# Token features, the small network on them and the stores moved one step earlier in an eight-core ConvNet block

### What does this kernel compute?

```
def _L0_conv_ref(x, w1, ..., v3):          # bottleneck block, NHWC, C 128 -> 64 -> 64 -> 128
    h = relu(_bn(conv1x1(x, w1)))
    h = relu(_bn(conv3x3(h, w2, feature_group_count=32)))
    h = _bn(conv1x1(h, w3))
    return relu(h + x)

def _L0_ffn_ref(x_bd, Wa, ba, Ws, bs):     # per token of 128 channels
    # x_ge: for 2 positions of a token, two numbers 0..15, each the first of 16 channels above 0.5,
    #       and channels 45 and 46; all else 0
    m_add = (x[..., 0] > 0.5) & (x[..., 1] > 0.5)
    m_sub = (x[..., 0] > 0.5) & ~(x[..., 1] > 0.5) & (x[..., 2] > 0.5)
    # two networks of three layers of 40 units (Wa, ba and Ws, bs), one chosen by m_add or m_sub
    y = where(m_add, pipeline(x_ge, Wa, ba), where(m_sub, pipeline(x_ge, Ws, bs), x_ge))
    # two results rounded and clipped to 0..15, one carry
    out = x with 2 * one_hot(res_lo) added at channels 32.., 2 * one_hot(res_hi) at 36.., carry at 40
    return out

x = x + _L0_conv_ref(_ln_c(x), ...)        # x (32, 56, 56, 128) float32
t = _to_tokens(x)
t = t + _L0_ffn_ref(_ln_t(t), ...)         # _ln_*: layer norm over the 128 channels
return t as images
```

### What does the change do?

The network of a group, its output operations and its store come one step earlier on each engine (step - 8 becomes step - 7, and so on), and there is one step less in all. On VectorE all seven parts of a group's features stand directly behind the inverse that they need; before, parts 0 to 2 stood at the end of that step and parts 3 to 6 at the start of the next. ScalarE's base tiles move to the end of its list, GpSimd's two parts of a base stand together, and in the last four groups GpSimd does all seven base tiles where ScalarE had done five. Waits that name the other stage's group are shifted with it.

```diff
@@ -73,15 +73,15 @@
 ACT_TILES, ACT_FIRST, FIRST = 3, 2, 5
-BASE_TILES, LAST_TILES, LAST = 1, 5, 4
-LAST_FREE = 3
+BASE_TILES, LAST_TILES, LAST = 1, 0, 4
+LAST_FREE = 2
 WARM = 6
 KEEP_WARM = 5
-STEPS = GROUPS + 12
+STEPS = GROUPS + 11
 FILLED, DRAINS = 6, 14
@@ -311,10 +311,10 @@
                     elif step < DRAINS:
                         at(step, GROUPS, load)
                         at(step - 4, GROUPS, copy_rows)
-                        at(step - 11, GROUPS, store)
+                        at(step - 10, GROUPS, store)
                     else:
                         at(step - 4, GROUPS, copy_rows)
-                        at(step - 11, GROUPS, store)
+                        at(step - 10, GROUPS, store)
                 for v in range(RING):
                     sp.wait_ge(out_stored[v], 16 * PAIRS)
...
@@ -511,37 +511,37 @@
...
                     else:
-                        at(step - 8, GROUPS, features)
+                        at(step - 7, GROUPS, features)
                         at(step - 5, GROUPS, conv2, 0)
-                        at(step - 10, GROUPS, outputs)
-                        at(step - 9, GROUPS, layer1, 2)
-                        at(step - 8, GROUPS, layer0, 0)
+                        at(step - 9, GROUPS, outputs)
+                        at(step - 8, GROUPS, layer1, 2)
+                        at(step - 7, GROUPS, layer0, 0)
                         at(step - 5, GROUPS, conv2, 1)
                         at(step - 2, GROUPS, transpose)
                         at(step - 5, GROUPS, conv2, -1)
-                        at(step - 8, GROUPS, layer0, 1)
-                        at(step - 9, GROUPS, layer2)
-                        at(step - 8, GROUPS, layer1, 0)
+                        at(step - 7, GROUPS, layer0, 1)
+                        at(step - 8, GROUPS, layer2)
+                        at(step - 7, GROUPS, layer1, 0)
                         at(step - 5, GROUPS, conv3)
                         at(step - 2, GROUPS, conv1)
-                        at(step - 8, GROUPS, layer0, 2)
-                        at(step - 8, GROUPS, layer1, 1)
+                        at(step - 7, GROUPS, layer0, 2)
+                        at(step - 7, GROUPS, layer1, 1)
             @block.scalar
             def _(act):
@@ -663,38 +663,38 @@
...
                         at(step - 5, GROUPS, h2_out)
                     elif step < DRAINS:
                         at(step - 2, GROUPS, normalise_act, 0)
-                        at(step - 9, GROUPS, h1_out, 0)
+                        at(step - 8, GROUPS, h1_out, 0)
                         at(step - 2, GROUPS, normalise_act, 1)
-                        at(step - 8, GROUPS, ft_out)
+                        at(step - 7, GROUPS, ft_out)
                         at(step - 3, GROUPS, win_out, 0)
-                        at(step - 9, GROUPS, h1_out, 1)
+                        at(step - 8, GROUPS, h1_out, 1)
                         at(step - 3, GROUPS, win_out, 1)
-                        at(step - 8, GROUPS, h0_out, 0)
+                        at(step - 7, GROUPS, h0_out, 0)
                         at(step - 5, GROUPS, h2_out)
-                        at(step - 8, GROUPS, base_act, 0)
-                        at(step - 8, GROUPS, base_act, 1)
                         at(step - 2, GROUPS, zt_out)
                         at(step - 1, GROUPS + BEHIND, roots)
-                        at(step - 9, GROUPS, yt_out)
-                        at(step - 8, GROUPS, h0_out, 1)
-                        at(step - 8, GROUPS, h0_out, 2)
+                        at(step - 8, GROUPS, yt_out)
+                        at(step - 7, GROUPS, h0_out, 1)
+                        at(step - 7, GROUPS, h0_out, 2)
+                        at(step - 7, GROUPS, base_act, 0)
+                        at(step - 7, GROUPS, base_act, 1)
                     else:
                         at(step - 3, GROUPS, win_out, 0)
-                        at(step - 8, GROUPS, base_act, 0)
-                        at(step - 8, GROUPS, base_act, 1)
-                        at(step - 9, GROUPS, h1_out, 0)
-                        at(step - 8, GROUPS, ft_out)
+                        at(step - 8, GROUPS, h1_out, 0)
+                        at(step - 7, GROUPS, ft_out)
                         at(step - 2, GROUPS, normalise_act, 0)
                         at(step - 2, GROUPS, normalise_act, 1)
-                        at(step - 9, GROUPS, h1_out, 1)
-                        at(step - 8, GROUPS, h0_out, 0)
+                        at(step - 8, GROUPS, h1_out, 1)
+                        at(step - 7, GROUPS, h0_out, 0)
                         at(step - 3, GROUPS, win_out, 1)
                         at(step - 5, GROUPS, h2_out)
                         at(step - 2, GROUPS, zt_out)
                         at(step - 1, GROUPS + BEHIND, roots)
-                        at(step - 8, GROUPS, h0_out, 1)
-                        at(step - 9, GROUPS, yt_out)
-                        at(step - 8, GROUPS, h0_out, 2)
+                        at(step - 7, GROUPS, h0_out, 1)
+                        at(step - 8, GROUPS, yt_out)
+                        at(step - 7, GROUPS, h0_out, 2)
+                        at(step - 7, GROUPS, base_act, 0)
+                        at(step - 7, GROUPS, base_act, 1)
             @block.gpsimd
             def _(pool):
@@ -766,14 +766,14 @@
                         at(step, GROUPS + BEHIND, scales)
                         at(step, GROUPS, normalise)
                     elif step < DRAINS:
-                        at(step - 8, GROUPS, base_pool, 1)
                         at(step, GROUPS + BEHIND, scales)
                         at(step, GROUPS, normalise)
-                        at(step - 7, GROUPS, base_pool, 0)
+                        at(step - 6, GROUPS, base_pool, 0)
+                        at(step - 6, GROUPS, base_pool, 1)
                     else:
-                        at(step - 8, GROUPS, base_pool, 1)
+                        at(step - 6, GROUPS, base_pool, 0)
+                        at(step - 6, GROUPS, base_pool, 1)
                         at(step, GROUPS + BEHIND, scales)
-                        at(step - 7, GROUPS, base_pool, 0)
             @block.vector
             def _(dve):
@@ -1029,71 +1029,71 @@
...
                         at(step - 7, 1, split_layer0)
                         at(step - 3, GROUPS + BEHIND, inverse, 0)
-                        at(step - 12, GROUPS, post, 6)
+                        at(step - 11, GROUPS, post, 6)
+                        at(step - 3, GROUPS + BEHIND, inverse, 1)
+                        at(step - 11, GROUPS, post, 7)
+                        at(step - 3, GROUPS + BEHIND, inverse, 2)
+                        at(step - 11, GROUPS, post, 8)
+                        at(step - 3, GROUPS + BEHIND, inverse, 3)
...
                         at(step - 8, GROUPS, features, 0)
                         at(step - 8, GROUPS, features, 1)
                         at(step - 8, GROUPS, features, 2)
+                        at(step - 6, 1, split_conv3)
+                        at(step - 8, GROUPS, features, 3)
+                        at(step - 8, GROUPS, features, 4)
+                        at(step - 8, GROUPS, features, 5)
+                        at(step - 8, GROUPS, features, 6)
+                        at(step - 2, GROUPS, stats1, 3)
...
                     else:
-                        at(step - 9, GROUPS, features, 3)
                         at(step - 3, GROUPS + BEHIND, inverse, 0)
-                        at(step - 9, GROUPS, features, 4)
+                        at(step - 11, GROUPS, post, 5)
                         at(step - 3, GROUPS + BEHIND, inverse, 1)
-                        at(step - 9, GROUPS, features, 5)
+                        at(step - 11, GROUPS, post, 6)
                         at(step - 3, GROUPS + BEHIND, inverse, 2)
+                        at(step - 11, GROUPS, post, 7)
+                        at(step - 3, GROUPS + BEHIND, inverse, 3)
+                        at(step - 11, GROUPS, post, 8)
                         at(step - 2, GROUPS, stats1, 1)
-                        at(step - 9, GROUPS, features, 6)
-                        at(step - 3, GROUPS + BEHIND, inverse, 3)
-                        at(step - 12, GROUPS, post, 5)
-                        at(step - 12, GROUPS, post, 6)
-                        at(step - 7, GROUPS, residual, 0)
-                        at(step - 12, GROUPS, post, 7)
-                        at(step - 7, GROUPS, residual, 1)
-                        at(step - 12, GROUPS, post, 8)
-                        at(step - 11, GROUPS, post, 0)
                         at(step - 2, GROUPS, stats1, 2)
-                        at(step - 7, GROUPS, stats2, 0)
-                        at(step - 2, GROUPS, stats1, 3)
-                        at(step - 1, GROUPS, stats1, 0)
-                        at(step - 7, GROUPS, stats2, 1)
-                        at(step - 11, GROUPS, post, 1)
```

(65 more changed lines are left out.)

### What did one profiled run look like?

How to read it: one execution, slowest core, us unless ns; L and a number is a source line. 1 busy time by engine, 2 the same in 40 slices (tenths; PEclk the granted TensorE clock), 3 DMA queues, 4 the chain that set the end, 5 groups by cost and what they waited for, 6 DMA issues and landing times.

```text
span 181.4 us, 4385 instructions; the slowest of 8 cores (177.3 to 181.4 us)
## 1 busy us (share of the span) xinstructions
PE 158.5 (87%) x1410; PEld 90.6 (50%) x1410; DVE 144.7 (80%) x642; ACT 122.2 (67%) x257; POOL 85.4 (47%) x201
## 2 busy tenths in 40 slices
PE   7919559997999999999999999999999989679650
PEld 3325223453455564648465574656555656447530
DVE  0387695489898979797979989796999897999453
ACT  3036972658597969698796968697575585787720
POOL 8367634115314839192845829194719080325000
PEclk9996996999999999999999999999999999999995
DMA  5980562053231403134250402222041120102513
GB/s 114 255 288 5 132 173 53 0 153 87 69 122 36 134 18 93 53 117 140 101 158 2 153 4 101 55 99 56 5 146 47 57 102 3 74 30 101 202 52 152
DMA packets 6582, 16.98 MB, mean 94 GB/s; under 512 B 928, under 2 KB 2848, under 8 KB 6560
## 3 DMA queue, kind: packets, MB, share of 16 engines
q1 hardware_dynamic: 6416, 16.56, 28.9%
q10 hardware_dynamic: 144, 0.15, 0.4%
HBM read 7.13 MB, written 6.42 MB: 75 GB/s over the span
## 4 chain that ended last, share of the span: by engine, by line
PE 70%; ACT 14%; DMA 6%; issue 3%; DVE 3%; POOL 2%; SPq 0%; ACTq 0%; DVEq 0%; POOLq 0%
PE p L398 19%; PE pm L469 17%; PE p L415 12%; PE p L373 6%; PE ph L455 5%; PE p L486 4%; PE pt L356 4%; ACT o_sb L612 4%; DMA x_sb<-x_dram 4%; ACT h_sb L585 3%; ACT win L573 2%; DMA win<-win 2%; ACT h_sb L639 2%; ACT zt_sb L559 2%; PE ph L432 1%
## 5 line engine op out<-in xcount | busy, mean ns | idle before, releaser
L469 PE MATMUL pm<-h_sb,late_sb 123*126 123x256 f32 (+1 forms) x168 | 39.4, 358 | 5.7 <-ACT h_sb L639 5.7
L398 PE MATMUL p<-win,late_sb 128*32 128x448 f32 x336 | 40.1, 570 | 2.2 <-DMA win<-win 1.3
L729 POOL TENSOR_SCALAR rs_sb<-stats 128x14 f32<-128x14 f32 x19 | 4.5, 238 | 74.0 <-DVE rs_sb L896 74.0
L746 POOL TENSOR_SCALAR o_sb<-o_sb,rs_sb 128x128 f32<-128x128 f32 x68 | 36.6, 550 | 0.6 <-DVE feat L943 0.6
L631 ACT ACTIVATE h_sb<-ph 123x512 f32<-123x512 f32 (+1 forms) x39 | 20.3, 520 | 18.8 <-PE ph L455 18.6
L760 POOL TENSOR_SCALAR z_sb<-x_sb,rs_sb 128x128 f32<-128x128 f32 x60 | 30.2, 516 | 2.7 <-POOL rs_sb L733 2.7
L469 PEld LDWEIGHTS pm<-h_sb,late_sb 123*126 123x126 f32 x168 | 26.2, 189 | 10.0 <-ACT h_sb L639 6.7
L585 ACT ACTIVATE h_sb<-p,bn_bias,bn_scale 64x448 f32<-64x448 f32 x28 | 20.2, 721 | 11.1 <-PE p L398 10.5
L849 DVE BATCH_NORM_STATS2 stats<-x_sb 128x6 f32<-128x256 f32 x56 | 21.7, 410 | 5.9 <-DMA x_sb<-x_dram 5.9
L415 PE MATMUL p<-w_sb,h_sb 128*64 128x128 f32 x392 | 24.5, 276 | 1.1 <-ACT h_sb L585 0.9
L415 PEld LDWEIGHTS p<-w_sb,h_sb 128*64 128x64 f32 x392 | 21.1, 137 | 5.5 <-ACT h_sb L585 4.5
(11 more groups left out here) (93 smaller groups left out, 244.3 us busy)
## 6 DMA issues: line engine op xcount, KB each, us to landing
x_sb<-x_dram SPq DMA_DIRECT2D x14, 448.0 KB, 3.9
out_dram<-o_sb SPq DMA_DIRECT2D x14, 448.0 KB, 2.5
win<-win SPq DMA_DIRECT2D x24, 114.0 KB, 2.8
late_sb<-late_dram SPq DMA_DIRECT2D x1, 544.0 KB, 9.1
win<-win SPq DMA_DIRECT2D x4, 85.5 KB, 2.5
early_sb<-early_dram ACTq DMA_DIRECT2D x1, 145.0 KB, 6.5
```

Source lines behind the costliest of these rows:

```text
L398: last = nc.tensor.matmul(p2[32 * b:32 * b + 32, 0:NH].rearrange("p (k a) -> p k a", k=NK), v2_sb[:, h, dx + 1, HALF * o:HALF * o + HALF], ...
L469: last = nc.tensor.matmul(ph1[0:UNITS * U1, first:first + n], l1_sb[:, p], h0_sb[:, c, n * p:n * p + n], start=(p == 0), stop=(p == 1))
L746: last = nc.gpsimd.tensor_scalar(o_sb[:, v, j], o_sb[:, v, j], rs_sb[:, w, 2, NJ + j:NJ + j + 1], rs_sb[:, w, 1, NJ + j:NJ + j + 1], ALU.m ...
```

### What were the times without the change?

| | |
|---|---|
| time, median of 3 runs | 184.04 us (182.77 to 184.51) |
| the profiled execution: its own time | 183.22 us |
| span of its slowest core (5) | 181.4 us |
| TensorE busy | 158.5 us, 87% |
| VectorE busy | 144.7 us, 80% |
| ScalarE busy | 122.2 us, 67% |
| GpSimd busy | 85.4 us, 47% |
| chain that ended last, TensorE's share | 70% |
| granted TensorE clock of the cores | 0.958 to 0.977 |

### Did it help?

Run time went up by 5.8%.

| | before | after |
|---|---|---|
| time, median | 184.2 us (182.77 to 184.51) | 194.69 us (194.04 to 194.82) |
| ratio, with its 95% interval | | 1.0578 [1.0518, 1.0639] |
| span of the profiled core | 181.4 us | 193.0 us |
| TensorE busy | 158.5 us, 87% | 161.9 us, 84% |
| VectorE busy | 144.7 us, 80% | 146.7 us, 76% |

What follows compares the result with a forecast made beforehand. TensorE was taken to bound the kernel, with a loop that had slack. 22 us lost, 5.2 and 1.6 won, a third of the loss allowed for gaps: 8 to 15 us slower, 11 likeliest, so 195 us, range 186 to 202.

Steps and rivals of the forecast that it cites:

- 10.6 us in late steps: Loop through features, conv2, root, inverse and scales in drain steps: 7.9 + 2.7 = 10.6 us where a step took 8.5.
- 12.6 where z transposes and their copy lie in it: The same loop in steps where z transposes and their copy come between: 12.6 us where a step took 10.4.
- some 10.5 in steady ones: Steady steps, by the same sum: about 10.5 us instead of 10.2, so they lose little each.
- the sum: First to last features: seven steps of 10.5, two of 12.6, three of 10.6, one about 9.4: 140 us instead of 118.
- 5.2 us would be won at the start: At the start, the first group's feature transposes could begin near 44 instead of 49.2 us, winning 5.2 us.
- the last groups would win 1.6 us: On the final path, ScalarE loses its five late base tiles, winning about 1.6 us.
- up to a third of the 22 us: Allowance on the 22 us lost from first to last features: a third, for operations that slip into the gaps.
- the 11: Likeliest slowdown of the whole kernel, 11 us, within 8 to 15 us slower.
- The rival: Loop closes within the old step, by earlier roots or more VectorE slack: about 180 us; faster by over 1% given 0.1.

### Why was the prediction right?

The prediction was 195 us, in a range of 186 to 202; measured were 194.69, against 184.2 before.

**The main cause.** The change puts VectorE's whole feature pass, 2.6 us, directly behind the inverse, and so into a loop of waits that runs once a step: conv2 on TensorE, its output on ScalarE, the root behind that in ScalarE's list, inverse on VectorE, scales on GpSimd, features and then the residual on VectorE, and from there to the next thing TensorE waits for, ahead of the next conv2. With the loop cut at one place, the root put ahead of conv2's output, the changed kernel took 184.43 instead of 194.69 us. With about 1 us of extra VectorE work a step inside the loop it took 216.76, a part of which is a lower TensorE clock, with the same work outside the loop 197.31.

| | root behind conv2's output | root ahead of it |
|---|---|---|
| kernel before | 183.5 to 184.2 us | 187.2 us |
| VectorE's order alone | 196.0 us | 189.9 us |
| whole change | 194.7 us | 184.4 us |

The table tells two things more. It is the order on VectorE that costs: with it alone, and the network where it was, the kernel took 196.0 us, and moving the network forward on top of that, with the base tiles, makes no clear difference (ratios to the kernel before 1.0639 [1.0597, 1.068] and 1.0578 [1.0518, 1.0639]). With the order alone the loop closes at another place, though: the residual and the output operations stand behind the feature pass, and the z transposes on TensorE wait for them. Once the loop is open, the forward move with the base tiles is worth 189.9 - 184.4 = 5.5 us; up to 2.6 of that may be the early root's own price: with the root ahead of it in ScalarE's list conv2's output comes later in the first steps, and conv3 waits 4.9 us for it without the move and 2.3 with it. The early root alone only costs (187.2), so the recovery is not a gain that any kernel would have had.

**Step by step.** That the loop would have 10.6 us in late steps, 12.6 where z transposes and their copy lie in it, and some 10.5 in steady ones: right in mechanism, a little long. On core 5, whose clock stayed up to the last but one of these rows, the timeline of TensorE in the kernel after has (only the rows of L432, the feature transposes):

```profile
111.03 0.37 PE L432 MATMUL ph<-ident_bf,feat 128*96 128x128 bf16 x3 [1.31 <-DVE feat L974]
123.19 0.37 PE L432 MATMUL ph<-ident_bf,feat 128*96 128x128 bf16 x3 [1.57 <-DVE feat L974]
135.36 0.37 PE L432 MATMUL ph<-ident_bf,feat 128*96 128x128 bf16 x3 [1.57 <-DVE feat L974]
145.54 0.37 PE L432 MATMUL ph<-ident_bf,feat 128*96 128x128 bf16 x3 [1.53 <-DVE feat L974]
155.72 0.37 PE L432 MATMUL ph<-ident_bf,feat 128*96 128x128 bf16 x3 [1.53 <-DVE feat L974]
165.90 0.37 PE L432 MATMUL p<-ident_bf,feat 128*96 128x128 bf16 x3 [1.53 <-DVE feat L974]
174.84 0.56 PE L432 MATMUL p<-ident_bf,feat 128*96 128x128 bf16 x3 [1.98 <-DVE feat L974]
```

The intervals are 12.2, 12.2, 10.2, 10.2, 10.2 and 8.9 us. They are shorter by about 0.4 than forecast because the sum took the scales' end from rows in which other feature operations lay among the inverse: from the start of inverse to the end of the scales it was 2.3 us there (143.29 to 145.63) and is 1.8 now (155.06 to 156.90). The steady steps came closest to no loss: of the seven the first takes 9.8 us, four take 10.1 to 10.3 without a wait, and only the last two take 10.7.

From first to last features the sum said 140 us for 118 before. Core 5 needed 174.84 - 38.92 = 135.9 us, 18 more than an undisturbed core before (core 4, 118.05); the profiled core needed 139.1. Of the 18 us, 7.5 lie in the last two intervals, which take 10.2 and 8.9 us where the steps that held the network alone had taken 6.4 and 5.2.

That 5.2 us would be won at the start: right. From the first conv3 to the first feature transposes it was 16.9 us before and is 11.2 now, 5.7 less.

That the last groups would win 1.6 us as ScalarE loses its base tiles: the wait went, but not the time. ScalarE copies the last features 0.41 us after their transposes began, not 1.96 us; still, from those transposes to the end of the span it is 14.25 us now and was 14.30 before, with a granted clock of 0.75 in that stretch instead of 0.84 and TensorE busy for 7.3 us instead of 6.0. That the clock took back what the wait gave is likely from this, but not shown.

That up to a third of the 22 us would be hidden by operations that slip into gaps: this was a guess, and nothing in the traces shows it. Without it the sum gives 15 us, with all of it 8, and the 11 lies between. What made the sum too large was the length of the loop; on core 5 18 - 5.7 = 12 us were left over, near the 10.5 measured, without any such term. So that the forecast came within half a microsecond of the time is luck: a guess stood where the loop's true length should have stood.

The rival, that the loop would close within the old step because roots come earlier (about 180 us), had the right lever in it: with the root really earlier the kernel is back at 184.43 us. In the changed kernel it does not come earlier, since conv2's output stands ahead of it. Even then the removed step gains nothing on the kernel before. VectorE's own round is 9.0 us in the late steps, where steps of 8.5 us had been possible, and it sets the last two intervals as well: 8.9 us each, where the network alone had taken 6.4 and 5.2.

### What carries over to other kernels?

When an operation is moved next to its producer, follow the chain from it through all engines until it comes back to the same instruction of the next step; if it does, no step can be shorter than that chain, whatever the engines' busy shares are. Slack outside such a loop (here VectorE waited up to 4.8 us a step for the root) says nothing about room inside it. A cheap cut can be a small operation that stands behind a large one in an in-order list without needing it, but it has to be tried in the kernel at hand: here the same cut gained 10.3 us in the changed kernel and cost 3.7 in the kernel before.

### What did the runs show of the hardware?

Short, regular waits of TensorE can cost clock as well as time. Windows of the kernel after on the profiled core, core 4 (length, then busy time and instructions of TensorE, its weight loads, VectorE, ScalarE, GpSimd, then the granted clock, the DMA share and GB/s):

```profile
132.00:135.00 3.00, 3.00 (x40) 1.82 (x39) 1.41 (x10) 1.68 (x4) 0.57 (x3) 1.00 0.03 5
135.00:137.60 2.60, 1.09 (x6) 0.63 (x5) 2.60 (x17) 1.86 (x4) 1.52 (x4) 1.00 0.46 176
137.60:140.00 2.40, 2.33 (x13) 0.84 (x14) 2.11 (x3) 0.47 (x1) 1.17 (x3) 0.61 0.00 0
140.00:141.20 1.20, 1.20 (x6) 0.89 (x5) 1.20 (x7) 0.28 (x1) 0.00 (x0) 0.50 0.00 0
141.20:144.00 2.80, 2.80 (x30) 1.09 (x29) 0.90 (x5) 2.16 (x4) 0.00 (x0) 0.94 0.01 3
```

After a stretch in which TensorE was busy for 1.09 of 2.60 us the granted clock went down to 0.50, which is 1.2 of 2.4 GHz, and came back within 4 us; a third of a conv2 (eight matmuls of L398, from 137.97) took 1.64 us in it instead of 0.96. Two of this core's late intervals were 1.6 us longer than on core 5 for that (13.74 and 11.77 instead of 12.17 and 10.18), so that 3.2 of its 139.1 us are clock. Core 5 had the same waits and kept its clock through these intervals, so the waits do not force the loss. That they make it possible is borne out by the other cores: in the kernel before, without these waits, the granted clock was 1.00 on all eight from 35 to 150 us; in the kernel after, with waits of up to 1.6 us, it was 1.00 on six from 45 to 150 us, 0.97 on core 4 and 0.98 on core 7; with the extra work inside the loop, and waits of 2.5 to 3.0 us, it was 0.86 on all eight from 130 to 180 us. The Trainium skill, in "TensorE: Matmul & The Clock Gate", Part 1, says that the engine's default state is the throttled one, at half rate, and that activity releases it; the 0.50 of this trace agrees.
